# Attention and the output combination in one block, with W_UV times W_O moved into the last attention unit

## What was changed

- `attend` and `combine` become one function and one block. Buffers of the two phases that don't live at the same time share one home in SBUF.
- The merge of W_UV and W_O is computed in the CORNER pair of the last unit, in the PSUM banks of the scores. Its operands are loaded in the unit before in 20 parts, each waiting for a count of finished scores.
- The rows and scales of tiles 0 and 1 are loaded during the last unit in eight parts, each waiting for a count of finished scores; the scales of these two tiles come over all partitions by DMA, not by a GpSimd broadcast. VectorE and ScalarE scale and split tile 0 behind the last FULL pairs.
- TensorE projects tile 0 before it weighs the last pair, then sums up, then projects tile 1 and the rest.
- A broadcast of 8 columns is the first one that GpSimd executes.
- The inversion of the early sums moves from the second FULL pair of the last unit to its CORNER pair; that of the late sums stands behind tile 1's finish.

The core of the diff (the homes, declarations and code that only moved from one function to the other are left out):

```diff
@@ -768,9 +780,13 @@
             if not (isinstance(m, int) and m == 0):
                 two(t + 2, unit, 0, LATE)
                 prev = FULL
+                closing = isinstance(m, int) and m == COUPLES - 1
                 if not (isinstance(m, int) and m == 1):
-                    with eng.Fori(1, m) as n:
+                    with eng.Fori(1, m - 2 if closing else m) as n:
                         two(t + 2 + 2 * n, unit, 2 * n, FULL)
+                if closing:
+                    two(t + 2 * m - 2, unit, 2 * m - 4, FULL)
+                    two(t + 2 * m, unit, 2 * m - 2, FULL)
 
     units(0, 0, 0, None)
     units(1, 4, 4, LATE)
...
         out_ps = ctx.enter_context(nc.psum_tensor("out_ps", [P, 4, 512], F32))
+
+        def by_heads(ap, width):
+
+            return ap.rearrange("p (h n) -> p h n", n=width)
+
+        wo_parts = [by_heads(keep.wo_first[:, :], DIM), by_heads(wo_rest[:, :], DIM)]
+        wo = [wo_parts[h // WO_FIRST][:, h % WO_FIRST, :] for h in range(HEADS)]
+        uv = by_heads(uv_flat[:, :], LAT)
+        merged_h, merged_l = by_heads(keep.merged_h[:, :], DIM), by_heads(top.merged_l[:, :], DIM)
+
+        rows, scale, rows_h, rows_l = ([by_heads(ap[:, :], P) for ap in pair] for pair in (
+            (top.rows, rows1), (keep.scale, scale1), (keep.rows_h, rows_h1), (keep.rows_l, rows_l1)))
+        x_in, lin_in, gate = ([ap[:, :] for ap in pair] for pair in (
+            (keep.x_in, keep.x_in1), (lin_in0, lin_in1), (gate0, gate1)))
+        late_sums = late_sums[0:(UNITS - EARLY) * UHEADS, :]
+        result = [sb(f"result{n}", [P, DIM]) for n in range(2)]
+
+        merge_ps = [score_ps[:, b // 2, (b % 2) * DIM:(b % 2 + 1) * DIM] for b in range(4)]
+        sum_ps = [score_ps[:, par, 0:DIM] for par in range(2)]
 
         zeroed = sem("zeroed")
         keys_in, values_in = sem("keys_in"), sem("values_in")
...
+        x_tiles = x.rearrange("(t p) n -> t p n", p=P)
+        out_tiles = out.rearrange("(t p) n -> t p n", p=P)
+
+        def rows_of(t, par, half):
+
+            unit, heads = bass.ds(t - par + half, 1), slice(half * UHEADS, (half + 1) * UHEADS)
+            return rows[par][:, heads, :], heads_out[unit, :, :].rearrange(
+                "a p (h t) -> (a p) h t", t=CT)[:, :, par * P:(par + 1) * P]
+
+        def scale_of(t, par):
+
+            return inverses[bass.ds(t - par, 2), :, par * P:(par + 1) * P].rearrange("u h t -> (u h) t")
+
+        def closes(unit, kind, k, before):
+
+            return not unit.has_next and kind == FULL and isinstance(k, int) and k == 2 * unit.couple - before
 
         def gather(eng, n, par, signal):
 
...
+                sp.wait_ge(rows_split, 2 * (t - 1))
+                for half in range(2):
+                    home, source = rows_of(t, par, half)
+                    sp.dma_start(home, source).then_inc(rows_in[par], 16)
+
+            def load_scale(t, par):
+
+                sp.dma_start(scale[par][0:1, :, :], scale_of(t, par).unsqueeze(0)).then_inc(scale_in[par], 16)
+
...
             sweep(sp, pair)
+            sp.wait_ge(heads_stored, 16 * (UNITS - 2))
+            sp.wait_ge(inverses_out, 16)
+            load_rows(2, 0)
+            load_scale(2, 0)
+            sp.wait_ge(scored, 2 * PAIRS)
+            load_rest(0, 0)
+            load_rest(1, 1)
+            load_rows(3, 1)
+            load_scale(3, 1)
+            sp.wait_ge(out_read, 2 * UNITS)
+            sp.dma_start(one_of(heads_out, UNITS - 1), head_rows[:, :]).then_inc(last_stored, 16)
+            sp.wait_ge(sums_read, UNITS)
+            sp.dma_start(sums_out[UNITS - 1].rearrange("(q g) t -> q (g t)", g=2), sums[0:P:32, :]).then_inc(last_stored, 16)
+            sp.wait_ge(sums_stored, 16 * (UNITS - 1))
             sp.wait_ge(heads_stored, 16 * (UNITS - 1))
-            sp.wait_ge(sums_stored, 16 * (UNITS - 1))
-            sp.wait_ge(weights_in, 32)
-            sp.wait_ge(inverses_out, 16)
+            sp.wait_ge(last_stored, 32)
+            sp.dma_start(late_sums, sums_out[EARLY:UNITS].rearrange("u h t -> (u h) t")).then_inc(late_in, 16)
+            for par in range(2):
+                load_rest(2 + par, par)
+                store(par, par)
+            sp.wait_ge(inverted, 2)
+            sp.dma_start(inverses[EARLY:UNITS].rearrange("u h t -> (u h) t"), late_sums).then_inc(late_out, 16)
+            with sp.Fori(1, COUPLES - 2) as n:
+                for par in range(2):
+                    tile(2 * n + par, par)
+            sp.wait_ge(late_out, 16)
+            for par in range(2):
+                tile(TILES - 4 + par, par)
+            for par in range(2):
+                store(TILES - 2 + par, par)
+            for par in range(2):
+                sp.wait_ge(stored[par], 16 * COUPLES)
 
         @block.gpsimd
         def _(pool):
...
             with pool.Fori(1, COUPLES - 1) as m:
                 for par in range(2):
                     during(2 * m + par, par)
+
+            pool.wait_ge(passed, 16 * (UNITS - 2))
+            weights = [(wo[h], w_o[:, h, :]) for h in range(HEADS)]
+            for n in range(4):
+                columns = slice(n * 512, (n + 1) * 512)
+                weights.append((uv_flat[:, columns], w_uv[:, columns]))
+            for n, (home, source) in enumerate(weights):
+                pool.wait_ge(scored, 2 * (PAIRS - 4 * COUPLES - 2 * (COUPLES - 1) + 4) + n)
+                pool.dma_start(home, source).then_inc(weights_in, 16)
             during(UNITS - 2, 0, has_second=False)
 
             pool.wait_ge(sums_stored, 16 * EARLY)
             pool.dma_start(early_sums[:, :], sums_out[0:EARLY].rearrange("u h t -> (u h) t")).then_inc(early_in, 16)
-
-            pool.wait_ge(scored, 2 * (PAIRS - 2 * COUPLES) + 1)
-            pool.dma_start(top.wo[:, :, :], w_o).then_inc(weights_in, 16)
             during(UNITS - 1, 1, has_next=False, has_second=False)
-            pool.wait_ge(summed_up, UNITS - 1)
-            pool.dma_start(top.uv[:, :, :], w_uv.rearrange("p (h l) -> p h l", h=HEADS)).then_inc(weights_in, 16)
             pool.wait_ge(inverted, 1)
             pool.dma_start(inverses[0:EARLY].rearrange("u h t -> (u h) t"), early_sums[:, :]).then_inc(inverses_out, 16)
+
+            def spread(par):
+
+                nc.gpsimd.partition_broadcast(scale[par], scale[par][0:1, :, :], channels=P).then_inc(scale_spread[par], 1)
+
+            pool.wait_ge(merge_split, HEADS)
+            pool.wait_ge(summed_up, UNITS - 1)
+            pool.wait_ge(heads_stored, 16 * (UNITS - 2))
+            pool.wait_ge(inverses_out, 16)
+            nc.gpsimd.memset(spread_first[:, :], 0.0).then_inc(spread_begun, 1)
+            for par in range(2):
+                for half in range(2):
+                    heads = slice(half * UHEADS, (half + 1) * UHEADS)
+                    home, source = rows_of(par, par, half)
+                    pool.wait_ge(scored, 2 * (PAIRS - 2 * (COUPLES - 1) + 1 + EARLY_PARTS * par + 2 * half))
+                    pool.dma_start(home, source).then_inc(early_rows, 16)
+                    pool.wait_ge(scored, 2 * (PAIRS - 2 * (COUPLES - 1) + 2 + EARLY_PARTS * par + 2 * half))
+                    pool.dma_start(scale[par][:, heads, :],
+                                   scale_of(par, par)[heads, :].partition_broadcast(P)).then_inc(early_rows, 16)
+            pool.wait_ge(spread_begun, 1)
+            nc.gpsimd.partition_broadcast(spread_first[:, :], spread_first[0:1, :], channels=P).then_inc(spread_begun, 1)
+
+            loaded = [pool.alloc_register(f"loaded{n}") for n in range(2)]
+            for register in loaded:
+                pool.reg_mov(register, 16)
+            with pool.Fori(1, COUPLES):
+                for par in range(2):
+                    pool.wait_ge(scale_in[par], loaded[par])
+                    pool.reg_add(loaded[par], loaded[par], 16)
+                    spread(par)
 
         @block.tensor
         def _(pe):
...
@@ -1084,6 +1250,8 @@
                 if kind == LATE and unit.has_next:
 
                     pe.wait_ge(q_split, 2 * n + 3)
+                if kind == LATE and not unit.has_next:
+                    pe.wait_ge(merge_split, HEADS - 2)
                 since(pe, exp_done, 2 * t - 1)
                 scores(0, par, slot, kind)
                 if prev in (LATE, FULL):
@@ -1091,6 +1259,8 @@
                     weigh(t - 1, 0, 1 - slot, prev, kind == CORNER)
                 if kind == LATE and unit.has_next:
                     pe.wait_ge(q_split, 2 * n + 4)
+                if kind == LATE and not unit.has_next:
+                    pe.wait_ge(merge_split, HEADS)
                 since(pe, exp_done, 2 * t)
                 scores(1, par, slot, kind)
                 if prev is not None:
@@ -1107,6 +1277,13 @@
                         for half in range(2):
                             pe.wait_ge(exp_done, 2 * t + 1 + half)
                             latent(unit.next_couple, 1 - par, half)
+                    else:
```

(143 more changed lines are left out.)

227 lines of the change are left out of this document (43 added, 184 removed).

## What the kernel has to compute

```python
xn = layernorm(x)
c_Q, c_KV = xn @ W_DQ.T, xn @ W_DKV.T
q = concat([per_head(c_Q @ W_UQ.T), rope(per_head(c_Q @ W_QR.T))])
k = concat([per_head(c_KV @ W_UK.T), rope(xn @ W_KR.T)])
v = per_head(c_KV @ W_UV.T)
scores = where(causal, clip(q @ k.T, -80, 80), -inf)
attn = softmax(scores / sqrt(192)) @ v
s = concat_heads(attn) @ W_O.T
g = silu(mixture_of_lora_experts(xn))      # "linear" in the kernel holds its argument
out = x + s * g
```

## Where the time went without the edit

| | before |
|---|---|
| median of 3 runs | 1446.24 us (1443.59 to 1446.68) |
| the profiled execution's own time | 1443.91 us |
| its span in the trace | 1442.4 us |
| TensorE matmul busy | 1379.0 us, 96% |
| VectorE busy | 1147.8 us, 80% |
| ScalarE busy | 782.7 us, 54% |
| GpSimd busy | 111.6 us, 8% |
| mean granted TensorE clock | 0.988 of full speed |

### One profiled run, no edit

One profiled execution on the slowest core, in us unless ns is written; L12 is line 12 of the kernel. 1 busy time (PEld: TensorE's weight loads), 2 busy tenths in 40 slices (PEclk: granted clock), 3 DMA queues, 4 the chain that ended last, 5 costly groups with the idle time before them and its releaser, 6 DMA issues. The chain is left out here.

```text
span 1442.4 us, 27855 instructions
## 1 busy us (share of the span) xinstructions
PE 1379.0 (96%) x9810; PEld 1128.1 (78%) x9810; DVE 1147.8 (80%) x1339; ACT 782.7 (54%) x861; POOL 111.6 (8%) x149
## 2 busy tenths in 40 slices
PE   7999689999999999999999999999999899599998
PEld 6888577788788788888788888887788788288887
DVE  7666478888889898989898898888788698576764
ACT  4233366675666666666666666667556566432221
POOL 0000121100110101010000100100000000112121
PEclk9999899999999999999999999999999999899999
DMA  8323666525434424242152421522412521345552
GB/s 302 119 84 126 162 183 176 184 85 153 125 96 141 127 84 127 84 127 84 55 152 59 122 89 55 146 65 60 127 55 84 193 60 53 118 133 168 168 175 88
DMA packets 112525, 172.77 MB, mean 120 GB/s; under 512 B 9288, under 2 KB 68968, under 8 KB 109672
## 3 DMA queue, kind: packets, MB, share of 16 engines
q1 hardware_dynamic: 98104, 111.10, 25.0%
q0 software_dynamic: 13552, 59.60, 14.1%
q10 hardware_dynamic: 832, 1.57, 0.5%
HBM read 123.75 MB, written 48.50 MB: 119 GB/s over the span
## 5 line engine op out<-in xcount | busy, mean ns | idle before, releaser
L1168 ACT CAST prob_h<-prob 128x1024 fp32r<-128x1024 f32 (+1 forms) x288 | 289.7, 1006 | 231.7 <-DVE prob L1252 184.3
L1021 PE MATMUL score_ps<-q_h,key_slot 64*128 64x512 f32 x1792 | 359.7, 394 | 12.1 <-DMA key_slot<-keys 11.2
L1162 ACT ACTIVATE prob<-score_ps 128x1024 f32<-128x1024 f32 (+1 forms) x288 | 281.8, 979 | 163.8 <-PE score_ps L1021 114.2
L1270 DVE TENSOR_TENSOR prob_l<-prob,prob_h 128x1024 fp32r<-128x1024 f32 (+1 forms) x288 | 335.9, 1166 | 39.7 <-ACT prob_h L1168 38.3
L1043 PE MATMUL out_ps<-prob_h,value_slot 64*128 64x512 f32 (+1 forms) x1792 | 340.6, 375 | 0.2
L1265 DVE TENSOR_TENSOR total<-total,prob 128x1024 f32<-128x1024 f32 (+1 forms) x256 | 294.9, 1152 | 0.0
L1252 DVE TENSOR_SCALAR prob<-prob 128x1024 f32<-128x1024 f32 x224 | 155.1, 693 | 82.7 <-ACT prob L1162 82.7
L1021 PEld LDWEIGHTS score_ps<-q_h,key_slot 64*128 64x128 f32 x1792 | 172.8, 185 | 51.1 <-issue 9.0
L1043 PEld LDWEIGHTS out_ps<-prob_h,value_slot 64*128 64x128 f32 x1792 | 172.6, 185 | 35.4 <-DVE prob_l L1270 2.3
L1021 PE MATMUL score_ps<-q_l,key_slot 64*128 64x512 f32 x896 | 178.6, 391 | 0.0
L1021 PE MATMUL score_ps<-rot_hh,key_slot 64*128 64x512 f32 x896 | 178.3, 390 | 0.0
(11 more groups left out here) (203 smaller groups left out, 1986.4 us busy)
## 6 DMA issues: line engine op xcount, KB each, us to landing
key_slot<-keys SPq DMA_DIRECT2D x144, 256.0 KB, 2.7
value_slot<-values SPq DMA_DIRECT2D x144, 128.0 KB, 2.0
rows<-heads_rows SPq DMA_DIRECT2D x32, 512.0 KB, 5.7
rot_hh<-turned POOLq DMA_DIRECT2D x30, 512.0 KB, 6.1
heads_rows<-head_rows POOLq DMA_DIRECT2D x15, 1024.0 KB, 9.9
turned<-rot_hl POOLq DMA_DIRECT2D x14, 1024.0 KB, 4.6
rot_l<-turned POOLq DMA_DIRECT2D x30, 256.0 KB, 7.7
wo<-in_w_o POOLq DMA_DIRECT2D x1, 4096.0 KB, 13.5
```

The costliest lines, as they stand in the source:

```text
L1021: mm = pe.matmul(score_ps[:, half, c * 512:(c + 1) * 512], keys_of[ROWS[r], :], moving[par][ROWS[r], half * HW + c * 512:half * HW + (c + ...
L1162: nc.scalar.activation(prob[half][:, 0:width], score_ps[:, half, 0:width], ACT.Exp, scale=QK_SCALE).then_inc(exp_done, 1)
L1168: nc.scalar.copy(prob_h[half][:, 0:width], prob[half][:, 0:width]).then_inc(high_done, 1)
L1270: nc.vector.tensor_tensor(p_l, p, p_h, ALU.subtract).then_inc(split, 1)
```

## Expected

TensorE was taken to bound the kernel, with the gain in the seam between attention and projection. The terms -31.8 + 13.5 + 3 + 1.5 - 6.6 gave -20.4, so 1426 us, range 1421 to 1434.

## Timing with the edit

The edit saved 1.5% of the run time.

| | before | after |
|---|---|---|
| median | 1445.51 us (1443.59 to 1446.68, 4 runs) | 1423.19 us (1419.73 to 1425.07, 4 runs) |
| the profiled execution's own time | 1443.91 us | 1422.12 us |
| its span | 1442.4 us | 1420.6 us |
| TensorE matmul busy | 1379.0 us, 96% | 1379.9 us, 97% |
| VectorE busy | 1147.8 us | 1148.5 us |

The ratio is 0.9845, with a 95% interval of 0.9825 to 0.9864: 22.3 us faster. The busy time of TensorE did not change by 1 us. So the gain is time in which it stood still. Busy time also holds matmuls that run at a lower clock or a slower pace; as will be seen, less time at the lower clock and a slower pace of the projections about cancel in it.

The account below looks back on a forecast made before the run.

Parts of the forecast that it names:

- The seam: Between the last interleaved weighing and the first projection: 36.0 us, of which about 4.2 stay, so about 31.8 us less.
- The projections themselves: Behind the seam: taken as a dense TensorE stream, with no term of its own in the sum.
- The merge in the CORNER pair of the last unit: 16 heads at 0.86 us, 13.7 us, in place of an idle 1.6, with a stall of about 1.4: +13.5 us.
- Four VectorE operations that scale and split tile 0: 1.2 us each in pairs of 6.8 us with 11% free, each holding TensorE for about 0.7 us: +3 us.
- Eight paced transfers and GpSimd's work: The eight paced transfers and GpSimd's descriptors may cost some 1.5 us.
- the 37 us that were feared: Each paced transfer holds the keys as W_O's did, 8 times 4.63 us, giving 1463 us; thought unlikely, no separate chance given.
- The wait for keys behind the 4 MB load of W_O, and the clock behind it: W_O in one transfer cost 4.63 us of waiting and some 2 us of clock; in 20 earlier parts, -6.6 us.

## Afterwards

### Why the prediction came out right, and which of its terms missed

The main cause of the 22 us is that TensorE no longer stands still in the last unit of attention and between it and the projections. From 1100 us on it waited 22.1 us in the kernel before and 0.9 us in the changed one. The longest stop, 12.9 us in the middle of the merge, ended when VectorE had scaled the first tile's rows, behind which the rest of the merge stood in its program; the scaling had itself waited for a GpSimd broadcast of the inverse sums. The next longest, 4.6 us, was for keys that the load of the weights held up. It also ran at half clock after two of those stops: the granted clock was 0.83 in the mean from 1120 to 1140 us and 0.66 from 1240 to 1260 us, and is 1.00 now. The two means stand for 6.8 and 13.6 us at the lower level of 1.2 GHz; of these TensorE worked from 1131.29 to 1135.7 and from 1255.48 to 1258.6, and half of each is lost, 2.2 and 1.6 us. 21.2 us of waits and 3.8 of clock, less 3.5 for a slower projection, make 21.5 of the 21.8 us between the two spans.

Which part brings how much: with the rows and scales of the first two tiles loaded only after the last scores, tile 0 projected behind the last weighing, and the merge still early, the kernel took 1432.4 us instead of 1423.2. So early rows, together with the early projection that they allow, are worth some 9 us, or 11 by the ratios to the kernel before that was measured beside each. With tile 0's projection alone put behind the last weighing it took 1425.0 us, and the trace shows 3.1 us of stops. The kernel before with nothing changed but W_O and W_UV loaded in 20 paced parts took 1436.5 us instead of 1444.0, so the paced weights are worth some 7 us.

The profiled executions give these steps free of what differs ahead of the last unit, if one takes the time from the sums in the last CORNER pair to the end: 323.7 us in the kernel before, 317.4 with paced weights alone, 312.2 in the changed kernel with late rows, 301.7 in the changed kernel. That is 6.4, 5.1 and 10.5 us. The middle step holds the merge's move to the corner, the one block, the loading of the weights one unit earlier and the slower projections together; no run takes them apart. These are single executions.

The prediction, point by point:

- **The seam, from the end of the last weighing that is interleaved with scores to the first projection, 31.8 us less: right.** It was 36.0 us in the kernel before. In the changed kernel the stretch from the end of the last interleaved weighing (1234.97) to the end of the projections (1416.50) is 181.5 us, and 768 projection matmuls at 231.2 ns are 177.6 of it, which leaves 4.0 us for the last weighing and the sums, where 4.2 were predicted.
- **The projections themselves, no change: missed.** The prediction took their stream over as it was. In the kernel before a matmul starts every 226.7 ns, in the changed one every 231.2 ns on average (the 48 of the last tile take 10.89 and 11.09 us). Over 768 that is 3.5 us. Exchanging the SBUF homes of the two merged matrices gave 231.6 ns, gathering tiles 2 to 15 in other PSUM banks 231.2 ns, so neither is the cause, which stays open.
- **The merge in the CORNER pair of the last unit, +13.5 us: right**, at 12.95 us. The stop in it is 0.94 us, not 1.4.
- **Four VectorE operations that scale and split tile 0, +3 us: missed, they cost some 0.3 us.** The prediction charged each operation of 1.2 us, less the free share of its pair, to TensorE at once. The step is also mis-summed: 11% of 6.8 us is 0.75 us free, which leaves 0.45 us an operation and 1.8 us in all, not 0.7 and 3. Neither sum came, for VectorE had both 11% of free time and a lead over TensorE's use of its result, and could spend both: from 1220 to 1240 us it is busy for 20.00 of 20.00 us beside a TensorE that waits for it once, at 1229.00, and loses 0.3 us. With one more such operation in each of the four pairs the trace does have stops, 2.5 us in all, so the limit lies at about one such operation a pair.
- **Eight paced transfers and GpSimd's work, +1.5 us: missed**, no cost is seen, and no trace either of the 37 us that were feared if each transfer held up the keys: from the last CORNER pair on TensorE has no wait for keys in the view of waits. The stretch from the first FULL pair to the last interleaved weighing took 94.46 us with the four VectorE operations and the eight transfers in it, against 96.64 before, and the 2.18 us between them are about the low clock's 2.2 alone, which leaves a few tenths at most for the operations and the transfers together.
- **The wait for keys behind the 4 MB load of W_O, and the clock behind it, -6.6 us: right.** The wait's part is 4.37 us, the clock's 2.18. With both W_O and W_UV in paced parts, and nothing else changed, the kernel before got 7.5 us faster.

The mechanism held: the seam, the merge and the keys, the three large terms, came as forecast. That the sum of -20.4 us came so close to the -21.8 of the traces is in part luck, because two missed terms stand against each other: 4.5 us of expected costs of which some 0.3 came, and 3.5 us of slower projections that the prediction did not have.

### What to carry to other kernels

Read a seam between two phases as a chain of its own: how long the engine that bounds both stands still there, what ends each wait, and at which clock it starts again. Moving the work between the phases should gain little by itself; no run moved it alone, but its durations say so (here the merge: 15.9 us of matmuls in the seam, of which 1.6 were lost to the low clock, and 13.7 us in the corner, which they made 12.95 us longer); what gains is that the transfer, the broadcast and the scaling that it stood behind are done while the engine is busy with something else. A large transfer in another queue can hold up small ones that are needed at once (here 12.1 us for keys that land in 2.7 us in the median), so pace it by the progress of the consumer. And an engine with a lead can take more than its free share for a few rounds before the bounding engine notices much (here one operation of 1.2 us in each of four pairs cost some 0.3 us in all, two cost 2.5 us of stops).

### What the runs showed of the hardware

- A stop of TensorE of 6.8 us was followed by a stretch at half clock: matmuls started 0.43 us apart from 1247.01 to 1250.6 us, with the rows loaded only after the last scores. Stops of up to 1.3 us, with tile 0's projection put behind the last weighing, had none: the granted clock stayed at 1.00.
- Beside a GpSimd broadcast VectorE's scaling of 128x1024 took 3.00 us in the kernel before (at 1251.82), and with no broadcast beside it 1.22 us, in the same kernel (at 1257.03) and in the last unit of the changed one. The Trainium skill, "SBUF — State Buffer", section "Who interferes with whom", says that a VectorE instruction with two SBUF inputs contends with a GpSimd instruction that reads SBUF. The traces agree. The small broadcast in the last unit took 0.36 us. The lines of the kernel before:

```profile
1249.41 4.48 POOL L1433 PARTITION_BROADCAST scale<-scale  x2 [97.19 <-issue]
...
1251.82 3.00 DVE L1498 TENSOR_TENSOR rows<-rows,scale 128x1024 f32<-128x1024 f32 x1 [11.29 <-POOL scale L1433]
...
1257.03 1.22 DVE L1498 TENSOR_TENSOR rows<-rows,scale 128x1024 f32<-128x1024 f32 x1
```
- The same matmul stream has several steady paces at full clock: 226.7 ns in the last unit of all kernels and in the projections of the kernel before, 231.2 ns in the projections of the changed kernel, 232.5 ns in the unit ahead of the last one, in both. Where they come from was not found.
